# Biases as matrix products, narrower value products, an earlier copy of the denominators, filling products in the last trip, and new orders, in a two-layer gated transformer block

### What does this kernel compute?

```python
xn = layernorm(x)
q, kv = xn @ Wq * scale, xn @ Wkv                  # 16 heads of 64; one kv head is key and value
kv = concat([null_kv, kv])
s = softmax(causal(q @ kv.T)) @ kv @ Wout          # layer 0 attention
g = silu((silu(xn @ wg.T) * (xn @ wu.T)) @ wd.T)
x = x + s * g
xn = layernorm(x)
q, k, v = split(xn @ W_qkv + b_qkv)                # 16 heads of 8
s = softmax(causal(q @ k.T / sqrt(8))) @ v @ W_proj + b_proj
h = relu((xn @ Win + bin)[..., None] * W1 + b1)
g = silu((einsum("btmh,mh->btm", h, W2) + b2) @ Wout + bout)
x = x + s * g
```

### What was edited?

Six things change.

- `denc` of trip i, a copy into `den_s`, waited for the whole output of the previous element (`out_made`). It now waits for the product `proj` to be filled and the bank of `ffo` to be drained.
- The bias of the attention output, four additions on VectorE, becomes a product at the start of `proj`'s group in PSUM: a matrix of ones by a matrix with the leading part of the bias in row 0 and the rest of it in row 32. The bias of the feed-forward output, four additions too, becomes row 31 of `wo1`, where the matching row of `g1` is made 1 by the bias `b2`. The semaphore `biased` goes.
- The product `vs` is 80 columns wide (64 of values and 16 of null scores) where it was 128.
- In the last trip 22 steps `warm.n.k` issue n products each, 78 in all, of 128 x 128 by 128 x 512 into the bank of the sums. Nothing reads them.
- The setup loads two more row blocks and makes `ones_two` and `bp_two` from them.
- The three lists have new orders and new banks throughout. LAST differs in banks and in the `warm` steps, FIRST and BOTH everywhere.

The diff, with the middle of the two long lists left out:

```diff
@@ -52,8 +52,8 @@
 RES = {}
 _at = 0
 for _name, _n in [("ident", P), ("wkv", P), ("vs", P), ("maskq", T), ("maskk", P), ("onehot", NG * 32), ("lowmask", 2),
-                  ("bqk", 2 * NG), ("bqk_low", 2 * NG), ("wv", P), ("bv", P), ("wp", P), ("bp", P), ("win", P),
-                  ("bin", 1), ("w1", NE), ("b1", NE), ("w2", NE * 32), ("b2", 1), ("wo1", P), ("bout", P)]:
+                  ("bqk", 2 * NG), ("bqk_low", 2 * NG), ("wv", P), ("bv", P), ("wp", P), ("win", P),
+                  ("bin", 1), ("w1", NE), ("b1", NE), ("w2", NE * 32), ("b2", 1), ("wo1", P)]:
     RES[_name] = (_at, _at + _n)
     _at += _n
 NRES = _at
...
 FIRST = steps("""
-    ln.0 nx.0 cut.0 xt.0:0 cut.2 kv:1 prep0.0:2 prep0.1:3 vs:4 sm.0.0.0:5 sm.0.0.1:4 sm.0.1.0:6 sm.0.0.2:3 prep0.2:5
-    sm.0.1.1:4 prep0.3:0 sm.0.1.2:6 sm.0.2.0:5 sm.0.2.1:2 sm.0.3.0:6 sm.0.3.1:5 sm.0.2.2:4 sm.0.3.2:6 max.0.0
...
-    st.0.14.0:0 st.0.15.0:6 st.0.14.1:4 st.0.15.1:2 st.0.14.2:5 st.0.15.2:6 av0.6.0:3 kv+:0 av0.6.1 av0.7.0:1
-    prep0.1+:5 av0.7.1 den.3 vs+:2 sm.0.0.0+:5 denc
+    ln.0 nx.0 cut.0 xt.0:0 cut.2 kv:1 prep0.0:2 prep0.1:3 vs:4 prep0.2:5 sm.0.0.0:6 sm.0.0.1:0 sm.0.1.0:1 sm.0.1.1:2
+    sm.0.0.2:3 prep0.3:0 sm.0.2.0:1 sm.0.3.0:5 sm.0.2.1:2 sm.0.3.1:1 sm.0.1.2:2 sm.0.2.2:6 sm.0.3.2:1 max.0.0
...
+    st.0.15.0:1 st.0.14.1:3 av0.6.0:6 st.0.15.1:2 av0.6.1 st.0.14.2:1 st.0.15.2:4 prep0.0+:6 kv+:5 av0.7.0:3
+    prep0.1+:6 av0.7.1 vs+:0 prep0.2+:1 sm.0.0.0+:6 sm.0.1.0+:3 sm.0.0.1+:4 down:2 den.3 sm.0.1.1+:5 denc sm.0.0.2+:2
 """)
 BOTH = steps("""
-    lt:1 prep0.2:6 sm.0.1.0:0 prep0.3:4 sm.0.2.0:3 rt:2 sm.0.0.1:0 norm.0:1 norm.1:2 sm.0.0.2:4 norm.2:3 sm.0.1.1:5
-    sm.0.2.1:6 out0.0 norm.3:1 norm.4:4 out0.1 sm.0.1.2:5 out0.2 sm.0.2.2:0 sm.0.3.0:3 gate.0:6 sm.0.3.1:4 out0.3
...
-    st.0.14.0:0 tr.2:4 prep0.0+:5 st.0.15.0:0 st.0.14.1:4 st.0.15.1:3 tr.3:2 prep0.1+:1 st.0.14.2:5 st.0.15.2:3 att:6
-    kv+:0 av0.6.0:6 proj:3 av0.6.1 av0.7.0:1 den.3 av0.7.1 denc vs+:3 sm.0.0.0+:0
+    lt:0 gate.0:1 prep0.3:6 sm.0.2.0:2 up.0:3 rt:5 sm.0.3.0:1 gate.1:6 norm.0:0 norm.1:4 up.1:2 norm.2:1 sm.0.2.1:5
+    norm.3:3 sm.0.1.2:0 out0.0 sm.0.3.1:6 sm.0.2.2:2 out0.1 sm.0.3.2:1 norm.4:4 out0.2 norm.5:5 out0.3 max.0.0
...
+    av0.7.1 st.1.3.2:4061 prep0.0+:3 kv+:5 av1.3.0:2 av1.3.1 vs+:6 tr.0:2 tr.1:4 tr.2:3 tr.3:5 prep0.1+:1 sm.0.0.0+:4
+    prep0.2+:0 att:5 sm.0.1.0+:2 sm.0.0.1+:1 sm.0.0.2+:3 proj:5 den.3 sm.0.1.1+:4 denc
 """)
 LAST = steps("""
-    lt:4 rt:3 norm.0:1 norm.1:2 norm.2:6 norm.3:5 norm.4:0 out0.0 norm.5:2 out0.1 norm.6:3 out0.2 norm.7:2 out0.3
-    out0.4 out0.5 out0.6 out0.7 ln.1 nx.1 xt.1:6 prep1.0:56 v1:0 s1:4 sm.1.0.0:3125 ex.0:6 ex.1:0 sm.1.0.1:4361 ex.2:0
-    ex.3:2 con.0:5 sm.1.0.2:0423 ex.4:6 ex.5:5 ex.6:1 mt.1.0:0 ex.7:6 prep1.1:42 st.1.0.0:5310 sm.1.1.0:6425
-    st.1.0.1:3160 sm.1.1.1:4231 st.1.0.2:5604 sm.1.1.2:2356 prep1.2:10 mt.1.1:4 con.1:1 av1.0.0:3 sm.1.2.0:5610
-    av1.0.1 st.1.1.0:4256 sm.1.2.1:3104 st.1.1.1:2563 st.1.1.2:1205 sm.1.2.2:6431 prep1.3:20 av1.1.0:5 mt.1.2:6
-    sm.1.3.0:4312 av1.1.1 st.1.2.0:0543 sm.1.3.1:6120 st.1.2.1:5436 sm.1.3.2:1524 st.1.2.2:3061 mt.1.3:4 ffo:2
-    av1.2.0:4 av1.2.1 st.1.3.0:3061 st.1.3.1:5243 st.1.3.2:0615 av1.3.0:2 av1.3.1 tr.0:4 tr.1:3 tr.2:0 tr.3:6 att:1
-    proj:5
+    lt:4 rt:3 norm.0:1 norm.1:2 norm.2:5 norm.3:6 norm.4:0 out0.0 norm.5:4 out0.1 norm.6:3 out0.2 norm.7:1 out0.3
+    out0.4 out0.5 out0.6 out0.7 ln.1 nx.1 warm.18.0 xt.1:2 warm.6.1 prep1.0:56 v1:0 s1:4 warm.2.2 sm.1.0.0:3125
+    warm.3.3 ex.0:6 ex.1:0 warm.1.4 sm.1.0.1:4361 ex.2:0 ex.3:2 warm.4.5 con.0:5 sm.1.0.2:0423 ex.4:6 ex.5:5 ex.6:1
+    warm.3.6 mt.1.0:0 ex.7:6 prep1.1:42 warm.5.7 st.1.0.0:5310 sm.1.1.0:6425 st.1.0.1:3160 sm.1.1.1:4231 warm.2.8
+    st.1.0.2:5604 sm.1.1.2:2356 prep1.2:10 mt.1.1:4 con.1:2 av1.0.0:3 sm.1.2.0:5610 av1.0.1 warm.3.9 st.1.1.0:4256
+    warm.2.10 sm.1.2.1:3104 st.1.1.1:2563 warm.1.11 st.1.1.2:1205 warm.2.12 sm.1.2.2:6431 prep1.3:20 av1.1.0:6
+    mt.1.2:5 warm.4.13 sm.1.3.0:4312 av1.1.1 warm.3.14 st.1.2.0:0543 warm.2.15 sm.1.3.1:6120 st.1.2.1:5436 warm.1.16
+    sm.1.3.2:1524 st.1.2.2:3061 mt.1.3:5 ffo:2 av1.2.0:4 av1.2.1 st.1.3.0:3061 warm.2.17 st.1.3.1:5243 st.1.3.2:0615
+    warm.5.18 av1.3.0:2 av1.3.1 warm.2.19 tr.0:4 tr.1:3 tr.2:0 tr.3:6 warm.5.20 att:1 warm.2.21 proj:5
 """)
...
@@ -188,7 +189,7 @@
             elif kind in ("av0", "av1"):
                 names = [stp[:2]] if stp[2] == 0 else []
             else:
-                names = [] if kind in ("ln", "nx", "max", "denc", "cut", "null") else [stp]
+                names = [] if kind in ("ln", "nx", "max", "denc", "cut", "null", "warm") else [stp]
             for name, b in zip(names, (SUMS,) if kind in ("den", "out0") else home):
                 self.unit[name, i] = (b, uses[b])
                 uses[b] += 1
@@ -248,6 +249,7 @@
         null_out = sb("null_out", [P, P])
         ident_b, maskk_b = sb("ident_b", [P, P], BF16), sb("maskk_b", [P, P], BF16)
         half_neg = sb("half_neg", [P, NB])
+        bp_two, ones_two = sb("bp_two", [P, P], F32R), sb("ones_two", [P, P], F32R)
 
 
         x_t, xn = sb("x_t", [P, NB, D]), sb("xn", [P, NB, D])
@@ -285,7 +287,8 @@
         stage = probs[1][:].rearrange("p h c -> p (h c)")
         scratch = probs[0][:].rearrange("p h c -> p (h c)")
         stage_o1 = o1[:].rearrange("p h c -> p (h c)")
-        stage_i, null_row = stage_o1.bitcast(I32), stage_o1[:, 3 * HID:3 * HID + D0]
+        stage_i, rows_in = stage_o1.bitcast(I32), stage_o1[:, 3 * T:3 * T + D0 + 2 * P]
+        null_row, bp_row, ones_row = rows_in[:, 0:D0], rows_in[:, D0:D0 + P], rows_in[:, D0 + P:]
 
         def R(name):
             return res[:, RES[name][0]:RES[name][1]]
@@ -330,7 +333,6 @@
         keys_added = counting("keys_added", 3 * H // 2)
         selected = counting("selected", H)
         rt_made = counting("rt_made", 1)
-        biased = counting("biased", 1)
 
         th_made = counting("th0_made", NHID + 1), counting("th1_made", 1)
 
@@ -491,7 +493,7 @@
                 return nc.scalar.activation(out, in_, ACT.Copy)
 
             nc.scalar.dma_start(res[:, 0:RES0], res_d[:, 0:RES0]).then_inc(res0_loaded, 16)
-            nc.scalar.dma_start(null_row, st2_d).then_inc(null_row_loaded, 16)
+            nc.scalar.dma_start(rows_in, st2_d).then_inc(null_row_loaded, 16)
             nc.scalar.dma_start(res[:, RES0:NRES], res_d[:, RES0:NRES]).then_inc(late_loaded, 16)
             nc.scalar.dma_start(stage[:, 1024:2048], stg_d[:, 1024:2048]).then_inc(null_loaded, 16)
             nc.scalar.dma_start(wout[:], wout_d.rearrange("(c p) n -> p c n", p=P)).then_inc(null_loaded, 16)
@@ -580,7 +582,8 @@
                     copy(o0[:, p, :], bank("av0", p)[:]).then_inc(drained("av0", p), 1)
                 elif kind == "denc":
                     if i >= 1:
-                        act.wait_ge(out_made, count(i - 1, out_made, 1))
+                        act.wait_ge(flow.filled(i - 1, "proj"), nth(i - 1, "proj"))
+                        act.wait_ge(flow.drained(i - 1, "ffo"), after(i - 1, "ffo"))
                     act.wait_ge(drained("down"), after(i, "down"))
                     act.wait_ge(filled("den"), nth(i, "den"))
                     ps = bank("den")
@@ -610,7 +613,7 @@
                     act.wait_ge(filled(stp), nth(i, stp))
                     nc.scalar.activation(g1[:], bank(stp)[:], ACT.Identity, bias=R("b2")).then_inc(drained(stp), 1)
                 elif kind == "ffo":
-                    act.wait_ge(biased, count(i, biased, 1))
+                    act.wait_ge(filled(stp), nth(i, stp))
                     nc.scalar.activation(th[:], bank(stp)[:], ACT.Tanh, scale=0.5).then_inc(th_made[1], 1)
                 elif kind == "av1" and stp[2] == 1:
                     g = stp[1]
@@ -677,6 +680,10 @@
                 setup(v.tensor_copy(spread[:].rearrange("p h n -> p (h n)"), stg("exp")))
                 setup(v.tensor_copy(ident_b[:], ident))
                 setup(v.tensor_copy(maskk_b[:], R("maskk")))
+                dve.wait_ge(null_row_loaded, 16)
+                setup(v.tensor_copy(ones_two[:], ones_row))
+                setup(v.tensor_copy(bp_two[:], bp_row))
+                setup(v.tensor_tensor(bp_two[32:64], bp_row[32:64], bp_two[32:64].bitcast(F32), ALU.subtract))
                 dve.wait_ge(setup_p, 1)
                 setup(v.tensor_copy(null_out[:], banks[SUMS][:, 0:P]))
                 dve.sem_inc(late_cut, 1)
@@ -856,9 +863,6 @@
                 elif kind == "ffo":
                     dve.wait_ge(filled(stp), nth(i, stp))
                     ps = bank(stp)
-                    for n in range(NB):
-                        last = v.tensor_tensor(ps[:, P * n:P * n + P], ps[:, P * n:P * n + P], R("bout"), ALU.add)
-                    last.then_inc(biased, 1)
                     dve.wait_ge(th_made[1], count(i, th_made[1], 1))
                     v.scalar_tensor_tensor(f1[:], th[:], 1.0, ps[:], ALU.add, ALU.mult).then_inc(drained(stp), 1)
```

(65 more changed lines are left out.)

6 lines of the change are left out of this document (removed).

### What does the profiler show before the change?

One profiled execution on the slowest core, in us unless ns is written; L12 is line 12 of the kernel. 1 busy time (PEld: TensorE's weight loads), 2 busy tenths in 40 slices (PEclk: granted clock), 3 DMA queues, 4 the chain that ended last, 5 costly groups with the idle time before them and its releaser, 6 DMA issues. The chain is left out here.

```text
span 2224.2 us, 45707 instructions
## 1 busy us (share of the span) xinstructions
PE 2120.0 (95%) x15408; PEld 1376.6 (62%) x15408; DVE 1681.5 (76%) x6000; ACT 1247.6 (56%) x2562; POOL 749.7 (34%) x1068
## 2 busy tenths in 40 slices
PE   6999999999999999999999999999999999999977
PEld 4675756657566665756656566565756657566543
DVE  7597786968868597786968868697786968868554
ACT  2556465674646656465564646646465564746634
POOL 4624333342424324333342424424333332424300
PEclk9999999999999999999999999999999999999977
DMA  5221212112121121212102121121212102121000
GB/s 171 62 46 31 70 38 63 38 31 58 38 64 40 50 49 31 69 40 64 37 24 65 39 63 38 48 51 30 67 45 64 38 20 70 38 59 38 23 2 6
DMA packets 86026, 106.51 MB, mean 48 GB/s; under 512 B 13857, under 2 KB 44193, under 8 KB 85665
## 3 DMA queue, kind: packets, MB, share of 16 engines
q1 hardware_dynamic: 84176, 101.31, 18.9%
...
## 5 line engine op out<-in xcount | busy, mean ns | idle before, releaser
L778 DVE CUSTOM_DVE_ANT_0 bank<-bank,res,s_null 128x512 f32<-128x512 f32 (+3 forms) x1024 | 521.0, 552 | 64.9 <-PE bank L986 54.4
L778 DVE CUSTOM_DVE_ANT_0 bank<-bank,res 128x512 f32<-128x512 f32 (+3 forms) x1024 | 467.9, 524 | 66.3 <-PE bank L999 50.1
L444 POOL TENSOR_SCALAR_AFFINE_SELECT probs<-probs 128x256 f32<-128x256 f32 x512 | 196.2, 410 | 782.4 <-ACT probs L553 782.4
L553 ACT ACTIVATE probs<-bank 128x384 f32<-128x384 f32 (+1 forms) x768 | 375.5, 532 | 98.9 <-PE bank L1022 92.1
L565 ACT ACTIVATE probs<-bank 128x384 f32<-128x384 f32 (+1 forms) x768 | 341.0, 540 | 64.1 <-PE bank L1036 61.0
L1021 PE MATMUL bank<-q_two,k_lead 128*128 128x256 f32 (+2 forms) x1024 | 338.4, 346 | 1.5 <-DMA q_max<-max_t 0.7
L1072 PE MATMUL bank<-probs,v 128*64 128x512 f32 (+3 forms) x2048 | 328.4, 444 | 4.7 <-PE bank L1086 2.7
L986 PE MATMUL bank<-k_lead,q_two 128*128 128x256 f32 (+2 forms) x1024 | 299.0, 358 | 30.6 <-DVE rowmax L778 26.6
L1022 PE MATMUL bank<-q_max,k_rest 128*128 128x256 f32 (+2 forms) x1024 | 313.7, 324 | 0.0
L778 DVE DVE_READ_ACCUMULATOR2_ANT rowmax<- 128x1 f32 x2048 | 283.5, 138 | 0.3
L457 POOL TENSOR_TENSOR key_sum<-key_sum,probs 128x512 f32<-128x512 f32 (+1 forms) x256 | 258.4, 1009 | 20.1
...
## 6 DMA issues: line engine op xcount, KB each, us to landing
...
q_max<-q_max SPq DMA_DIRECT2D x128, 128.0 KB, 2.3
...
q_st<-max_t SPq DMA_DIRECT2D x128, 8.0 KB
...
```

Source lines behind the costliest of these rows:

```text
L444: last = nc.gpsimd.affine_select(pr[:, j], pr[:, j], [[0, 2], [1, P]], ALU.is_ge, 0.0, base=0, channel_multiplier=-1)
L553: nc.scalar.activation(probs[0][:, h % GH, a:b], ps[:, 0:b - a], ACT.Exp, scale=float(D0) ** -0.5).then_inc(drained(stp), 1)
L778: last = v.tensor_tensor_reduce(ps[:, at:at + w], ps[:, at:at + w], R("maskq")[:, T - w:T], 1.0, s_null[:, h, qb:qb + 1] if layer == 0 els ...
```

### How long did it take before?

| | before |
|---|---|
| median of 3 runs | 2228.79 us |
| the profiled execution | 2225.92 us |
| its span | 2224.2 us |
| TensorE matmul busy | 2120.0 us, 95%, 15408 instructions |
| VectorE busy | 1681.5 us, 76% |
| ScalarE busy | 1247.6 us, 56% |
| GpSimd busy | 749.7 us, 34% |

### What was expected?

The prediction took TensorE to bound the kernel almost everywhere. Its terms, -3 (values), +6.3 (bias product), -9 (order, relief, early copy) and -6.5 (last trip), summed to about -12 us: 2217 us, range 2198 to 2233.

### What happened to the run time?

Faster: a run takes 1.5% less time than it did.

The kernel after takes 2196.3 us (median of 4 runs, 2192.73 to 2198.44), against 2227.95 us for the kernel before in the same comparison. The ratio is 0.9852, 95% interval 0.9836 to 0.9868: 1.5% faster. The time lies 1.7 us under the low end of the predicted range.

The account below looks back on a forecast made before the run.

Parts of the forecast that it names:

- the last trip: Layer 1 alone, TensorE idle about 34 of 124 us: 78 filling products mostly in gaps, net 6 to 7 us off.
- What can be won there is the 3.2 us of idle time per trip, and work taken off TensorE itself.: Steady state: TensorE busy 131.8 of 135 us, so only idle time and TensorE's own work could yield gains.
- order, relief of VectorE and early copy together: Trips: less TensorE waiting, put at 0.6 us per trip, 9 us; called the least certain term.
- the bias product: Attention bias: one 512-column product more per trip on TensorE, 16 x 395 ns, 6.3 us added.
- VectorE's relief: Per trip, eight additions of 0.29 us go; matters because TensorE's idle time is mostly waits for row maxima, 26.6 us.
- The earlier copy of the denominators: Trips: part of the 0.6 us per trip, 9 us, shared with VectorE's relief and the new orders; no size alone.
- The sum of the middle: Terms outside the last trip: -3 for values, +6.3 for the bias product, -9 for order, relief and early copy.
- Values of 80 columns: Values' products, 19.2 us over all trips: 80 columns for 128 would save 7.2 us by columns; 3 us taken.
- The alternative named in the prediction: Values' products: if the weight load behind each product limits them, narrowing saves nothing; no chance given.
- the output additions: Last trip: these additions leave the path, 1 us off.
- the clock: Last trip: fillers should lift the granted clock from 0.78; about 20 us lost to it, perhaps half on the path.
- fillers that overrun: Last trip: some filling products overrun their gap and delay what follows, about 4 us added.

### Why was the prediction wrong?

The prediction was 2217 us with a range from 2198 to 2233; the kernel took 2196.3 us, from 2228.0, a gain of 31.7 where 12 was forecast. The direction and the last trip were right. The term that failed is the one for the 15 middle trips.

**The main cause.** The new order takes away time that was shown as busy but in which TensorE stood between two products: in 13 trips its busy time fell from 1696.0 to 1665.8 us, 2.3 us per trip, while its idle time stayed (3.3 and 3.4 us per trip). The whole kernel gains by it only because the change also shortens the chain that closes each trip. That chain is the output product, VectorE's output operations, the copy of the denominators, their transposes, VectorE's reciprocals, and the next transposes on TensorE. With the new order and the old code the kernel took 2238.9 us, slower than before (ratio 1.0045, 1.0022 to 1.0069): TensorE's busy time was down to 129.3 us per trip from 130.5, but its idle time was up from 3.3 to 5.7. With the new code and the old order it took 2231.4 us, no change (1.0008, 0.9997 to 1.002), with 130.7 us busy and 3.5 idle. With both, but without the filling products, it took 2202.9 us, and with everything 2196.3 us.

**"What can be won there is the 3.2 us of idle time per trip, and work taken off TensorE itself."** This is the step that failed, and it mis-sized one term: order, relief of VectorE and early copy together were put at 9 us and brought about 30 (26.2 us in the middle, and the 5.4 us that the bias product costs, less 1.4 us from the narrower values). The ends of pipelined matmuls in the profile are modelled, so short stalls between two products count as busy. Counted by distances between starts beyond the usual one, each trip has 1.8 to 2.5 us fewer of such stalls. Two parts shrank. Changes of the shape of the weights went from 94 to 85 per trip, and the stalls at them by 0.8 to 1.4 us. Short stalls inside a line of code shrank by 1.3 to 1.6 us, about half of it at the row-tiled score products of layer 1 (32 x 128 weights), whose busy time fell from 86.8 to 78.5 us in 13 trips. That a change of shape costs time by itself was shown by adding 32 per trip between otherwise equal products: 0.16 us each. The Trainium skill, in "TensorEngine Tiling (Array Packing)", section "Key Properties", says that changing the tiling mode drains TensorE. The extra time at each change fits this, and 0.16 us is its price here; whether it is a drain the traces do not show, and the section gives no price.

**VectorE's relief was said to matter because most of TensorE's idle time is a wait for VectorE's row maxima.** In 13 middle trips these waits were indeed 26 of 43 us. But with all eight additions gone and the old order, TensorE still waited 21.0 us at the main group of score products, 21.3 before. In the new order those waits are gone with or without the additions. What the relief does is to take the four additions of the attention bias off the head of the closing chain. With only these put back, the kernel took 2212.5 us, 16.2 us more, and TensorE waited 17.8 us in 13 trips for the reciprocals, against 3.3.

**The earlier copy of the denominators** was lumped with the order and given no size. In the finished kernel it is worth 5.9 us (2202.2 us when the copy waits for the whole output again); in the new order with the additions on VectorE it is worth 14.7 us (2238.9 to 2224.1). The two edits shorten the same chain, so their worth does not add: a trip takes 135.05 us with neither, 133.3 with the early copy alone, 132.1 with the new biases and values alone, 131.6 with both.

**The sum of the middle.** Forecast were -3 for the values, +6.3 for the bias product and -9 for order and relief, -5.7 us together. Measured were -32.1 us in 15 trips and +5.9 us before them, where more of the next element is begun, -26.2 together. The forecast had 0.6 us per trip for order, relief and early copy, and said that nothing in the trace prices an order. The distances between starts and the number of shape changes in both lists would have priced part of it.

**Values of 80 columns.** Sized at 3 us; the busy time of these products over all trips fell by 1.4 us, from 19.2 to 17.8, and the usual distance between their starts did not move (0.112 us with 128 columns and with 80). The alternative named in the prediction, that the weight load behind each product limits them, fits this: products of 512 columns with the same size of weights start 0.23 us apart, so 128 columns alone would not need 0.112 us. The Trainium skill, "TensorE: Matmul & The Clock Gate", section "LDWEIGHTS (loading the stationary operand)", has a weight load depend on its columns alone, about 107 ns for 128 by its formula. The 112 ns between starts are near it; the profile itself shows each of these loads as 192 ns long.

**The bias product** was sized at 0.395 us, 6.3 us in all. It shows 0.50 us busy, 8.0 in all, but the next product starts 0.34 us behind it, which makes 5.4 us. It was counted as pure cost; with the four additions in its place the kernel took 16.2 us more.

**The last trip** was right: -6.5 us forecast, -7.0 measured. The filling products explain it. Without them the end took 111.5 us at a granted clock of 0.74, with them 104.7 us at 0.89, and the end before took 111.7. So the 1 us forecast for the output additions was at most 0.2, and how the rest divides between the clock (10 us off) and fillers that overrun (4 us on) was not measured. The forecast described one gap wrongly: the wait of 10 us for the normalised input is at the very start of the kernel, and the one in the last trip was 5.4 us.

What stays open: which moves in the new lists took away the short stalls inside a line, whether all of what is missing at changes of shape comes from their number, and what the feed-forward additions and the narrower values are worth apart. Together they come to about 0.4 us per trip (133.3 us with both as before and 132.9 with both changed, the attention additions on VectorE and the early copy in each), but the granted clock fell at two boundaries in the first of these kernels and at eight in the second, which blurs this figure.
